# Layer 1 of a four-layer block: gathered rows weighted by TensorE instead of VectorE, score maxima by one reduction, and a later close of each token tile

## What was changed

The weighted sums of table B's rows leave VectorE. ScalarE makes for each head a 128x128 diagonal matrix of the weights (identity times one weight per token), and TensorE multiplies the gathered row tile by that diagonal and accumulates in the tile's output: 16 matmuls where there were two with `oacc`. Four of the eight diagonals lie in the buffer of `hg`. A gather of table B now waits for TensorE's last use of the old row. The close of a tile (`finish` on TensorE) moves from the next tile's score groups to its fourth step. Four `max` instructions on a group of scores become one `tensor_reduce`. ScalarE makes the convolution's last tap, with its bias, from PSUM, and VectorE adds the other three. The two dot products write their unused products over the gathered rows instead of into `hacc` and `jk`. The weave's weight for the state-space part goes from 4.2 to 3.8 on the three engines, and some empty steps go.

```diff
--- before.py
+++ after.py
@@ -1072,8 +1072,7 @@
             lin = sb("lin", [128, 16])
             hacc = sb("hacc", [128, 512])
             hg = sb("hg", [128, 512])
-            jk = sb("jk", [128, 512])
-            oacc = sb("oacc", [128, 256])
+            dg = [sb(f"dg{i}", [128, 128])[:, :] for i in range(4)] + [hg[:, i * 128:(i + 1) * 128] for i in range(4)]
             hgT = sb("hgT", [128, 512])
             ph.close()
             gflat = GA[:, :, :].rearrange("p a b -> p (a b)")
@@ -1218,25 +1217,29 @@
                     chain(pe, p[:, :], [(xn[:, k, ts], Pi[:, k, :]) for k in range(2)]).then_inc(*PR.pe.tick("hid", t))
 
                 def finish(t):
+
                     p = psk.fill("peer", t)
                     pe.wait_ge(*PR.act.has("hgT", t))
-                    pe.wait_ge(*PR.dve.has("oacc", t, 7))
                     pe.wait_all(psk.freed("peer", t))
                     for m in range(2):
                         ms = slice(m * 128, (m + 1) * 128)
-                        i = chain(pe, p[:, ms], [(Po[:, k, ms], hgT[:, k * 128:(k + 1) * 128]) for k in range(4)]
-                                  + [(oacc[:, ms], ident[:, :])])
-                    i.then_inc(*PR.pe.tick("out", t))
+                        chain(pe, p[:, ms], [(Po[:, k, ms], hgT[:, k * 128:(k + 1) * 128]) for k in range(4)], stop=False)
+                        for h in range(8):
+                            pe.wait_ge(*PR.act.has("dg", t, h))
+                            pe.matmul(p[:, ms], GB[:, h, 512 + m * 128:640 + m * 128], dg[h], start=False, stop=h == 7,
+                                      skip_group_check=True).then_inc(*PR.pe.tick("oacc", t, m, h))
 
                 first_half(0)
                 for t in range(NT):
-                    for _ in range(6):
-                        yield
-                    yield
+                    for _ in range(3):
+                        yield
+                    if t:
+                        finish(t - 1)
+                    for _ in range(4):
+                        yield
                     for i, _ in enumerate(pe_route(pe, t + 2) if t + 2 < NT else iter(range(4))):
                         yield
-                        if i == 1 and t:
-                            finish(t - 1)
+                        if i == 1:
                             yield
                     p = psk.fill("hgT", t)
                     pe.wait_ge(*PR.act.has("hg", t))
...
@@ -1253,7 +1256,7 @@
 
             def pe(pe):
                 pe_all(pe, pe_keys(pe))
-                weave((pe_mamba(pe), 4.2), (pe_peer(pe), 1.0))
+                weave((pe_mamba(pe), 3.8), (pe_peer(pe), 1.0))
                 layer_end(pe, *names)
 
 
@@ -1273,14 +1276,12 @@
                         dve.tensor_copy(xsb[:, :, 0:3], xsb[:, :, BW:BW + 3]).then_inc(*MA.dve.tick("halo", n))
                     for i in range(4):
                         dve.wait_ge(*MA.act.has("xs", n, i))
-                        dve.wait_ge(*MA.dve.has("y", n - 1, gate_slot.index(i)))
-                        dve.tensor_scalar(tm[i][:, :], xsb[:, i, 0:BW], cw[:, i, 0:1], None, ALU.mult).then_inc(
-                            *MA.dve.tick("conv0", n, i))
-                        for k in range(1, 4):
-                            dve.wait_ge(*MA.dve.has(f"conv{k - 1}", n, i))
+                        for k in range(3):
+                            if k:
+                                dve.wait_ge(*MA.dve.has(f"conv{k - 1}", n, i))
                             dve.scalar_tensor_tensor(out=tm[i][:, :], in0=xsb[:, i, k:k + BW], scalar=cw[:, i, k:k + 1],
                                                      in1=tm[i][:, :], op0=ALU.mult, op1=ALU.add).then_inc(
-                                *MA.dve.tick(f"conv{k}" if k < 3 else "conv", n, i))
+                                *MA.dve.tick(f"conv{k}" if k < 2 else "conv", n, i))
                         yield
                     for i in range(4):
                         e1, e2 = tm[exp_slot[i]], tm[relu_slot[i]]
@@ -1343,9 +1344,9 @@
                     p = psk.tile("rt", t, g)
                     dve.wait_ge(*PR.dve.has("gt", t - 1))
                     dve.wait_ge(*PR.pe.has("rt", t, g))
-                    for i in range(4):
-                        v = dve.max(mx[:, 4 * g + i, :], p[:, i * 128:(i + 1) * 128])
-                    v.then_inc(*PR.dve.tick("mx", t, g))
+                    dve.wait_ge(*PR.dve.has("mx0"))
+                    dve.tensor_reduce(mx[:, 4 * g:4 * g + 4, 0], p[:, :].rearrange("p (i k) -> p i k", i=4), AX.X, ALU.max).then_inc(
+                        *PR.dve.tick("mx", t, g))
                     dve.wait_ge(*PR.dve.has("mx", t, g))
                     for i in range(4):
                         v = dve.max_index(mi[:, 4 * g + i, :], mx[:, 4 * g + i, :], p[:, i * 128:(i + 1) * 128])
...
@@ -1373,8 +1375,8 @@
                     for h in range(8):
                         dve.wait_ge(*PR.act.has("xt", t))
                         dve.wait_ge(*GAT[0][h].has(t))
-                        dve.wait_ge(*(PR.dve.has("lin", t, h - 2) if h > 1 else PR.dve.has("lout", t - 1)))
-                        dve.tensor_tensor_reduce(out=(hacc, jk)[h % 2][:, 0:256], in0=xt_[:, :], in1=GA[:, h, 0:256], scale=1.0,
+                        dve.wait_ge(*PR.dve.has("lout", t - 1))
+                        dve.tensor_tensor_reduce(out=GA[:, h, 0:256], in0=xt_[:, :], in1=GA[:, h, 0:256], scale=1.0,
                                                  scalar=0.0, op0=ALU.mult, op1=ALU.add, accum_out=lin[:, h:h + 1]).then_inc(
                             *PR.dve.tick("lin", t, h))
                         if h == 3:
@@ -1397,37 +1399,27 @@
                     yield
                     for i, _ in enumerate(dve_route(dve, t + 2) if t + 2 < NT else iter(range(4))):
                         yield
-                        if i == 1 and t:
-                            dve_finish(dve, t - 1)
+                        if i == 1:
+                            if t:
+                                dve_finish(dve, t - 1)
                             yield
                     for h in range(8):
                         dve.wait_ge(*PR.act.has("hg", t))
                         dve.wait_ge(*GAT[1][h].has(t))
-                        if h > 1:
-                            dve.wait_ge(*PR.dve.has("lin2", t, h - 2))
-                        dve.tensor_tensor_reduce(out=(hacc, jk)[h % 2][:, :], in0=hg[:, :], in1=GB[:, h, 0:512], scale=1.0,
+                        dve.wait_ge(*PR.act.has("dg", t - 1, 7))
+                        dve.tensor_tensor_reduce(out=GB[:, h, 0:512], in0=hg[:, :], in1=GB[:, h, 0:512], scale=1.0,
                                                  scalar=0.0, op0=ALU.mult, op1=ALU.add, accum_out=lin[:, 8 + h:9 + h]).then_inc(
                             *PR.dve.tick("lin2", t, h))
                         if h % 2:
                             yield
                     dve.wait_ge(*PR.dve.has("lin2", t, 7))
                     dve.tensor_tensor(lin[:, 8:16], lin[:, 8:16], gt_[:, :], ALU.mult).then_inc(*PR.dve.tick("lout", t))
-                    dve.wait_ge(*PR.dve.has("lout", t))
-                    dve.wait_ge(*PR.pe.has("out", t - 1))
-                    dve.tensor_scalar(oacc[:, :], GB[:, 0, 512:768], lin[:, 8:9], None, ALU.mult).then_inc(
-                        *PR.dve.tick("oacc", t, 0))
-                    for h in range(1, 8):
-                        dve.wait_ge(*PR.dve.has("oacc", t, h - 1))
-                        dve.scalar_tensor_tensor(out=oacc[:, :], in0=GB[:, h, 512:768], scalar=lin[:, 8 + h:9 + h],
-                                                 in1=oacc[:, :], op0=ALU.mult, op1=ALU.add).then_inc(*PR.dve.tick("oacc", t, h))
-                        if h % 3 == 2:
-                            yield
                     yield
                 dve_finish(dve, NT - 1)
 
             def dve_finish(dve, t):
                 ts = slice(t * 128, (t + 1) * 128)
-                dve.wait_ge(*PR.pe.has("out", t))
+                dve.wait_ge(*PR.pe.has("oacc", t, 1, 7))
                 dve.wait_ge(*x_before(t // 4))
                 dve.tensor_tensor(xT[:, :, ts], xT[:, :, ts], psk.tile("peer", t)[:, 0:256].rearrange("p (m t) -> p m t", m=2),
                                   ALU.add).then_inc(*x_add(psk, t // 4, "peer", t))
...
@@ -1448,11 +1440,13 @@
                     for i in range(4):
                         act.wait_ge(*MA.dve.has("halo", n))
                         act.wait_ge(*MA.pe.has("xs", n, i))
-                        act.activation(xsb[:, i, 3:3 + BW], psm.tile("xs", n, i)[:, :], ACT.Copy).then_inc(
-                            *psm.emptied(MA.act, "xs", n, i))
+                        act.wait_ge(*MA.dve.has("y", n - 1, gate_slot.index(i)))
+                        act.activation(xsb[:, i, 3:3 + BW], psm.tile("xs", n, i)[:, :], ACT.Copy)
```

(38 more changed lines are left out.)

## What the kernel has to compute

```python
# state-space part
xc = conv_general_dilated(xc, conv_w, (1,), ((K - 1, 0),), ...)   # K = 4 taps for each channel
xs = silu(swapaxes(xc + conv_b, 1, 2))
...
# expert part; best of each set of 128 keys, 2 sets for each of 8 heads
sx, ix = lax.top_k(sim[0], PK_TOPK)
sy, iy = lax.top_k(sim[1], PK_TOPK)
...
scores, pk = lax.top_k(all_scores, 1)
A_in, B_in, A_out, B_out = in_a[indices], in_b[indices], out_a[indices], out_b[indices]
gate = relu(scores)
hidden = x @ W_in.T
lin = einsum('bnd,bnhkd->bnhk', x, A_in) * gate
hidden = hidden + einsum('bnhk,bnhkd->bnd', lin, B_in)
hidden = gelu(hidden)
out = hidden @ W_out.T
lout = einsum('bnd,bnhkd->bnhk', hidden, A_out) * gate
out = out + einsum('bnhk,bnhkd->bnd', lout, B_out)
```

## Baseline

| what | value |
|---|---|
| median of 3 runs | 4358.55 us (4356.02 to 4363.13) |
| profiled execution, its own time | 4359.94 us |
| its span in the trace | 4358.2 us |
| TensorE matmul busy | 3727.6 us (86%) |
| TensorE weight load busy | 2077.1 us (48%) |
| VectorE busy | 2642.6 us (61%) |
| ScalarE busy | 1605.4 us (37%) |
| GpSimd busy | 1097.7 us (25%) |
| mean granted TensorE clock | 0.912 |

### Profiler output for the unedited kernel

How to read it: one execution, slowest core, us unless ns; L and a number is a source line. 1 busy time by engine, 2 the same in 40 slices (tenths; PEclk the granted TensorE clock), 3 DMA queues, 4 the chain that set the end, 5 groups by cost and what they waited for, 6 DMA issues and landing times.

```text
span 4358.2 us, 48810 instructions
## 1 busy us (share of the span) xinstructions
PE 3727.6 (86%) x17428; PEld 2077.1 (48%) x17428; DVE 2642.6 (61%) x6706; ACT 1605.4 (37%) x2878; POOL 1097.7 (25%) x1141
## 2 busy tenths in 40 slices
PE   8799998668777776767768999999899999999997
PEld 6477785335333333323325666665654444444432
DVE  4433344456888888888884223222467777777781
ACT  2333333322221222222222222222234676656677
POOL 0511111132444444444441222222111010100101
PEclk7899999878888888888877999999899999999999
DMA  4356562014555455545541000000000000000000
GB/s 150 136 192 207 199 212 89 14 44 151 174 159 167 152 160 173 160 145 159 174 145 39 1 1 1 1 1 0 20 1 1 1 1 1 11 11 1 1 1 20
DMA packets 96163, 356.70 MB, mean 82 GB/s; under 512 B 15440, under 2 KB 42720, under 8 KB 85936
## 3 DMA queue, kind: packets, MB, share of 16 engines
q0 software_dynamic: 57328, 301.90, 21.5%
q1 hardware_dynamic: 37504, 49.58, 3.3%
q10 hardware_dynamic: 1088, 2.10, 0.1%
HBM read 322.32 MB, written 31.20 MB: 81 GB/s over the span
## 4 chain that ended last, share of the span: by engine, by line
PE 62%; DVE 26%; ACT 7%; issue 5%; POOL 0%; DMA 0%; DVEq 0%; SPq 0%; ACTq 0%; POOLq 0%
PE ps L171 49%; PE ps L2070 5%; DVE pm L2254 4%; PE ps L1663 2%; DVE hacc L1392 2%; DVE mi L1351 2%; DVE oacc L1421 2%; DVE tm L1281 2%; DVE mx L1347 1%; PE ps L1704 1%; ACT P L2401 1%; DVE hacc L1408 1%; DVE jk L1408 1%; PE ps L536 1%; DVE lo L2225 0%
## 5 line engine op out<-in xcount | busy, mean ns | idle before, releaser
L2254 DVE TENSOR_REDUCE pm<-ps 128x1 f32<-128x512 f32 (+3 forms) x1280 | 694.2, 603 | 148.0 <-PE ps L171 142.9
L2401 ACT ACTIVATE P<-ps 128x512 f32<-128x512 f32 (+3 forms) x1280 | 588.8, 548 | 215.1 <-PE ps L171 213.5
L1534 POOL DMA_INDIRECT gathB<-in_tab,idx x256 | 290.3, 1134 | 555.4 <-DVE oacc L1421 504.8
L1534 POOL DMA_INDIRECT gathA<-in_tab,idx x256 | 284.8, 1113 | 218.4 <-DVE gte L1365 116.0
L2449 POOL TENSOR_SCALAR_AFFINE_SELECT P<-P 128x256 f32<-128x256 f32 x256 | 103.8, 409 | 918.3 <-ACT P L2401 913.8
L171 PE MATMUL ps<-KS,QS 64*128 64x512 f32 (+3 forms) x1280 | 301.1, 422 | 17.6 <-DVE pm L2254 3.9
L2070 PE MATMUL ps<-P,Va 128*32 128x512 f32 (+3 forms) x2560 | 300.0, 541 | 11.4 <-POOL P L2449 6.1
L171 PE MATMUL ps<-QS,KS 64*128 64x512 f32 (+3 forms) x1280 | 284.8, 421 | 7.4 <-DVE xT L2207 4.4
L171 PE MATMUL ps<-f,K 128*128 128x512 f32 x1024 | 262.7, 410 | 7.4 <-POOL f L1851 5.4
L171 PEld LDWEIGHTS ps<-KS,QS 64*128 64x128 f32 x1280 | 138.3, 184 | 240.2 <-DVE pm L2254 85.9
L171 PE MATMUL ps<-WS,xn 128*128 128x512 f32 x512 | 244.8, 619 | 0.0
(11 more groups left out here) (364 smaller groups left out, 7091.0 us busy)
## 6 DMA issues: line engine op xcount, KB each, us to landing
xs_sorted<-zero SPq DMA_DIRECT2D x1, 9088.0 KB, 33.9
xs<-xs_sorted SPq DMA_DIRECT2D x71, 128.0 KB, 3.1
ys_sorted<-ys SPq DMA_DIRECT2D x71, 128.0 KB, 1.8
gathA<-in_tab,idx POOLq DMA_INDIRECT x256, 5.2
gathB<-in_tab,idx POOLq DMA_INDIRECT x256, 5.1
out<-xT SPq DMA_DIRECT2D x8, 512.0 KB, 3.1
xT<-in_x SPq DMA_DIRECT2D x4, 512.0 KB, 9.2
xT<-in_x ACTq DMA_DIRECT2D x4, 512.0 KB, 8.7
```

What stands on the lines that cost most here:

```text
L1534: pool.indirect_dma_start(out=(GA, GB)[half][:, h, :], out_offset=None, in_=d[f"tab{half}"], in_offset=bass.IndirectOffsetOnAxis(ap=idx[t ...
L2254: dve.tensor_reduce(pm[:, 2 * pr + hh, qt, c:c + 1], psx.tile("s", j, pr, qt, c, hh)[:, 0:w], AX.X, ALU.max).then_inc(*psx.emptied(PP.dve, ...
L2401: act.activation(P_[:, hh, off:BW], psx.tile("s2", j, n, kt, pr, hh)[:, off:BW], ACT.Exp).then_inc(*psx.emptied(MN.act, "s2", j, n, kt, pr ...
```

## Measured

The edit saved 2.7% of the run time.

The changed kernel took 4242.4 us (median of 8 runs, 4241.51 to 4247.6) against 4358.93 us beside it: a ratio of 0.9733, 95% interval 0.9723 to 0.9744, 116.5 us saved. All of it lies in layer 1. In the profiled executions its last close, VectorE's last addition of a tile to `xT`, began at 2295.0 us before and at 2179.2 us after. The title calls the close of a tile later; TensorE's part of it moved the other way, to an earlier place among the next tile's steps, and VectorE's part stayed where it was.

The account below looks back on a forecast made before the run. It took the busiest engine of layer 1's woven stage as the bound: TensorE in the lead saves 80 us, VectorE 195. The middle, about 130 us saved, gave 4,230 us, between 4,160 and 4,315.

Parts of the forecast that it names:

- VectorE's saving: Layer 1's woven stage: sums, maxima and a convolution product leave VectorE, 5.3 us a tile, 171 us in all.
- the 0.60 borrowed from layer 3's: Score maxima on VectorE: four reductions near 0.60 us, 2.4 us a tile, replace sixteen max instructions, 3.5 us.
- TensorE's rise: Woven stage: sixteen matmuls for two, 28 more records a tile at 0.136 us, 3.8 us a tile, 122 us.
- a hope for more clock: TensorE in the woven stage: being busier, it may be granted more clock than 0.85; no size given.
- The rule that the busiest engine keeps its 85%: Woven stage after the change: TensorE becomes busiest with 950 us, so the stage takes 950/0.85 = 1,120 us.
- the forecast's 80 and 195: Woven stage: 80 us saved if TensorE sets the pace (1,120 us), 195 if VectorE still does (1,005 us).
- The 130 that was named: Whole kernel: about 130 us saved, the middle between TensorE and VectorE setting the pace.
- The rival, a ring from TensorE's sums over the gathers: Second gathers wait for TensorE's previous tile sums; 2 us in each of 32 tiles gives 4,422 us; slower: 0.06.
- the 9 us of the prediction: Issuing a tile's second gathers, inside the new ring: 8 x 1.13 us.

## Afterwards

### Why the prediction was right

**The cause.** The kernel fell from 4358.9 to 4242.4 us because the weighted sums of gathered rows left VectorE, the busiest engine of layer 1, and because TensorE closes the tile early enough for that to pay. With the sums put back on VectorE, and with them the weave's weight of 4.2 and two empty steps, the kernel took 4315.2 us; with TensorE's close alone put back at the next tile's score groups, 4519.6; with both put back, 4345.2. So the pair is worth 103 us of the 116.5; the remaining 14 came with the cheaper maxima, ScalarE's convolution tap and the in-place products. The shares depend on what stands beside them: with the sums on TensorE, putting back the old maxima and the old tap cost 34 us. Moving the sums has even its sign from the close: it gains 73 us with the early close and loses 174 with the late one. The early close gains with either, 30 us and 277.

**VectorE's saving, forecast at 171 us, was 159.** The sums were priced right: 224 x 0.484 + 32 x 0.353 = 120 us. The reduction took 0.68 us and not the 0.60 borrowed from layer 3's, so the maxima gave 26 us and not 36; the convolution gave 15. The Trainium skill, in "VectorE: DVE Perf Modes", section "Rules for kernel authors", calls `tensor_reduce` the slowest operation of that engine and advises to consider restructuring where it stands on a hot path. The rows here differ: it took 0.68 us for 128x512 from PSUM, where a `scalar_tensor_tensor` of 128x512 took 0.75, and it took the place of 4 x 0.22 us of the max instruction, so it won by 0.2 us.

**TensorE's rise, forecast at 122 us with a hope for more clock, was 57.** The new records cost 0.153 us each, 1,024 of them 157 us, less 25 for the 128 old records with `oacc`. That would have been 132 us, but the other matmuls of the stage got cheaper as the mean granted clock rose from 0.84 to 0.93, a mixture of the two levels, 1.2 and 2.4 GHz, that holds more of the upper. What the engine did before the rise: it was idle for 1129 - 944 = 185 us of the stage where it had been idle for 1245 - 887 = 358. Five groups of other matmuls (scores, input and output projection, `B`, hidden) took 513 us in the place of 571; the 128 records of the output projection alone fell from 71.8 to 56.5. The forecast had the direction of the clock right and put no number to it. An estimate of what it was worth: making each new sum twice added 99 us to TensorE's work and 74 to the stage, so the 132 - 57 = 75 us spared here stand for some 56 us of the gain.

**The rule that the busiest engine keeps its 85% gave the right number, in part by luck.** The forecast took 1,200 us for the stage before and 830 of them for TensorE, added 122 us of new matmuls, and divided 950 by 0.85: TensorE busiest, in a stage of 1,120 us. Measured were 944 us in 1,129, 84%, with VectorE at 917, 81%. But the stage before had 1,245 us and TensorE 887 us of work in it. The start was 57 us too low and the rise 65 us too high, and the two cancelled. From the measured start the same steps give (887 + 122)/0.85 = 1,187 us for TensorE in the lead, 58 saved, and (1,076 - 171)/0.85 = 1,065 us for VectorE in the lead, 180 saved. The 116.5 us saved lie between these, as they lie between the forecast's 80 and 195. The 130 that was named was a choice near the middle, with no sum behind it.

**Where the other 43 us of VectorE's saving went.** Into waits for TensorE, mostly in the stretch where it makes the state-space block's `d` between tile work: that wait rose from 62.8 to 98.8 us. With each of the new sums made twice the kernel took 85 us more; with half of them left out, 48 us less of TensorE's work, it took 27 us less. With 41 us of work put back on VectorE, by then the less busy of the two, it took 34 us more. So the forecast's picture of one busiest engine that sets the pace is too simple: the chain runs over both, and each engine's work is charged at part of its length.

**The rival, a ring from TensorE's sums over the gathers, did not come in the changed kernel, but stands close by.** The second gathers of a tile now wait for TensorE's sums of the tile before; the prediction named 2 us a tile, 64 us, as the price if that reached the pace. In the changed kernel VectorE waited 2.8 us in all for gathered rows. With TensorE's close put back at the score groups the kernel took 277 us more, 8.7 us a tile, and the ring did not bind where the prediction looked: VectorE waited 23.5 us for the rows of table B, but 135.6 us for those of table A, which stand behind table B's in GpSimd's order. That the close in the fourth step is what keeps the ring slack was the step missing from the argument.

**What stays open.** With the sums on VectorE the early close gained 30 us. TensorE's order and its waits differ between the two kernels in many places, and no run takes them apart. Nor is the weave's weight of 3.8 tried alone; it was changed together with the sums, as the number of steps of a tile changed with them, so the 73 us hold the weight's share too.

### What to carry to other kernels

Work moved from the busiest engine to the next one should be priced on both, and the load of the second tried by doubling it: here 99 us more of TensorE's work lengthened the stage by 74 us, which says that little more can go there. The price on the second engine is not fixed either: here TensorE's granted clock rose from 0.84 to 0.93 as its idle time fell, and 132 us of new matmuls added 57 us of busy time. When the engine that reads a gathered buffer last changes, the refill of that buffer hangs on the new reader's place in its own order, and so does every gather queued behind it; here the reader had to move up with the work, or the kernel took 277 us more. Whether a part of a change gains at all can depend on its partner, so a part should be judged with its partner in both positions.

### What was not expected of the hardware

- A gather of 128 rows shows 1.01 us of issuing at the median but follows its neighbour after 1.31 us, with 0.30 us of "issue" between them. Eight take 11 us of GpSimd's queue and not the 9 us of the prediction.
- TensorE did more work at little more busy time. The granted clock's mean rose by 0.09 when its idle time fell by half, and stayed at 0.93 with each of the new sums made twice, 99 us more of work. With TensorE's close put back later its idle time was 420 us, and the clock 0.84 again.
- ScalarE's diagonals are cheap. One shows 0.39 us, but 248 of them kept the engine busy for 78.7 us, 0.32 us each, and four in a row took 1.26 to 1.28 us.
